# Reordering the start-up work of a linear-attention and ternary-FFN kernel, and moving one intermediate from PSUM to SBUF

**Trace summary.** One profiled execution on the slowest core, in us unless ns is written; L12 is line 12 of the kernel. 1 busy time (PEld: TensorE's weight loads), 2 busy tenths in 40 slices (PEclk: granted clock), 3 DMA queues, 4 the chain that ended last, 5 costly groups with the idle time before them and its releaser, 6 DMA issues.

```text
span 276.0 us, 5389 instructions
## 1 busy us (share of the span) xinstructions
PE 260.1 (94%) x2048; PEld 247.6 (90%) x2048; DVE 226.7 (82%) x409; ACT 151.9 (55%) x229; POOL 140.2 (51%) x98
## 2 busy tenths in 40 slices
PE   8799888889999999999999999999999999999991
PEld 8775787879899999999999999999999999999980
DVE  2898998789997697997867879899978869557983
ACT  4488945765572765654726256547264453423652
POOL 1666876871855535508455355184654335222651
PEclk9999999999999999999999999999999999999998
DMA  6950317173000010000000000000000000100012
GB/s 203 310 191 0 101 61 260 42 243 99 2 0 2 0 40 1 2 0 2 1 0 2 1 2 1 2 0 0 2 0 2 0 2 1 40 0 4 0 38 76
DMA packets 9032, 11.99 MB, mean 43 GB/s; under 512 B 518, under 2 KB 6448, under 8 KB 9008
## 3 DMA queue, kind: packets, MB, share of 16 engines
q1 hardware_dynamic: 8864, 11.53, 12.9%
q10 hardware_dynamic: 144, 0.13, 0.1%
HBM read 10.61 MB, written 1.05 MB: 42 GB/s over the span
## 4 chain that ended last, share of the span: by engine, by line
PE 73%; DVE 12%; issue 5%; ACT 5%; DMA 3%; SPq 1%; POOL 1%; POOLq 0%; DVEq 0%; ACTq 0%
PE ps L418 16%; PE ps L543 15%; PE ps L509 9%; PE ps L511 8%; PE ps L490 7%; PE ps L579 5%; PE ps L528 5%; DMA raw<-wq_t 3%; PE ps L450 3%; PE ps L608 2%; PE ps L515 2%; DVE by_cos L1004 1%; ACT by_sin L720 1%; DVE qf L1064 1%; ACT w_hi L720 1%
## 5 line engine op out<-in xcount | busy, mean ns | idle before, releaser
L1430 POOL TENSOR_TENSOR q_lo<-qf,q_hi 128x512 fp32r<-128x512 f32 x31 | 45.5, 1467 | 41.0 <-ACT q_hi L720 41.0
L1425 POOL TENSOR_TENSOR by_sin<-by_sin,cos_sin 128x1024 f32<-128x1024 f32 x17 | 42.4, 2496 | 33.8 <-ACT by_sin L720 33.8
L720 ACT ACTIVATE by_sin<-ps 64x1024 f32<-64x1024 f32 (+1 forms) x42 | 39.4, 939 | 30.3 <-PE ps L418 29.3
L511 PE MATMUL ps<-state,qf 128*128 128x129 f32 x224 | 43.3, 275 | 0.0
L418 PE MATMUL ps<-xc_lo,w_hi 128*128 128x256 f32 x136 | 38.8, 285 | 2.6 <-issue 2.2
L418 PE MATMUL ps<-xc_hi,w_hi 128*128 128x256 f32 x136 | 38.4, 282 | 0.0
L418 PE MATMUL ps<-xc_hi,w_lo 128*128 128x256 f32 x136 | 38.4, 282 | 0.0
L543 PE MATMUL ps<-wo_hi,at_lo 128*128 128x256 f32 x124 | 35.1, 283 | 3.4 <-DVE at_lo L1108 3.4
L543 PE MATMUL ps<-wo_lo,at_hi 128*128 128x256 f32 x124 | 34.8, 280 | 0.0
L543 PE MATMUL ps<-wo_hi,at_hi 128*128 128x256 f32 x124 | 34.7, 280 | 0.0
L1451 POOL TENSOR_TENSOR w_hi<-by_cos,w_hi 114x256 fp32r<-114x256 f32 (+1 forms) x23 | 16.8, 740 | 34.2 <-ACT w_hi L720 34.1
(11 more groups left out here) (141 smaller groups left out, 702.4 us busy)
## 6 DMA issues: line engine op xcount, KB each, us to landing
raw_ffn<-wo_t SPq DMA_DIRECT2D x4, 512.0 KB, 3.5
raw_ffn<-wq_t SPq DMA_DIRECT2D x3, 512.0 KB, 10.1
raw_ffn<-w_t SPq DMA_DIRECT2D x2, 682.0 KB, 4.9
xt<-x_t SPq DMA_DIRECT2D x4, 256.0 KB, 7.3
cos_sin<-tables SPq DMA_DIRECT2D x4, 256.0 KB, 4.0
x_all<-x_seq SPq DMA_DIRECT2D x1, 1024.0 KB, 6.7
out<-x_all SPq DMA_DIRECT2D x7, 128.0 KB, 1.7
raw_ffn<-w_t SPq DMA_DIRECT2D x1, 570.0 KB
```

The costliest lines, as they stand in the source:

```text
L511: last = nc.tensor.matmul(o, qf[(GROUPS * pair + g) % 2][:, h, c * P:(c + 1) * P], state[:, g, 0:VW], start=False, stop=True)
L720: return nc.scalar.activation(out_ap, in_ap, ACT.Copy)
L1425: nc.gpsimd.tensor_tensor(by_sin[u % 2][:, :, :], by_sin[u % 2][:, :, :], sin, ALU.mult).then_inc(g_sin, 1)
L1430: nc.gpsimd.tensor_tensor(q_lo[n % 2][:, :, :], qf[(GROUPS * pair + g) % 2][:, :, c * P:(c + 1) * P], q_hi[n % 2][:, :, :].bitcast(F32), A ...
```

**Starting point.**

| quantity | before |
|---|---|
| median of 3 runs | 277.96 us (277.85 to 278.98) |
| profiled execution | 277.96 us, span 276.0 us |
| TensorE (PE) busy | 260.1 us (94%) |
| VectorE (DVE) busy | 226.7 us (82%) |
| ScalarE (ACT) busy | 151.9 us (55%) |
| GpSimd (POOL) busy | 140.2 us (51%) |
| mean granted TensorE clock | 0.996 |
| 20 to 30 us: PE, DVE, POOL busy | 9.37, 9.23, 6.88 us |
| 30 to 40 us: PE, DVE, POOL busy | 8.16, 9.97, 9.86 us |
| 60 to 70 us: PE, DVE, POOL busy | 8.46, 9.93, 2.18 us |
| 70 to 80 us: PE, DVE, POOL busy | 9.76, 9.64, 7.56 us |

**Reference program.**

```python
# x: (1, 1024, 256); 16 query heads, 4 key/value heads, head size 128
q, k, v = x @ Wq.T, x @ Wk.T, x @ Wv.T            # split into heads
q = q * cos + rotate_half(q) * sin                 # the same for k
qf, kf = elu(q) + 1, elu(k) + 1                    # k and v repeated for 4 heads
# causal linear attention, per head and position s:
state += kf[s] outer v[s];  z += kf[s]
out[s] = (qf[s] @ state) / (qf[s] @ z + 1e-6)
x = layernorm(x + out @ Wo.T)
w1q, w3q, w2q = ternary(w1), ternary(w3), ternary(w2)   # hidden size 682
x = layernorm(x + (silu(x @ w1q.T) * (x @ w3q.T)) @ w2q.T)
```

**Patch.** The first intermediate of unit 2 goes to by_cos in SBUF for both chunks, and the projection of unit 3 no longer waits for it to be read. ScalarE splits Q2 ahead of the copy of K and copies V of chunk 1 after the exponentials of unit 2. VectorE's times_cos(3) moves in slot 2 from the front to behind split_x(1). The splits of 7, Q1, 8, V and 9 move to later slots or places, and V comes ahead of 9.

```diff
--- before.py
+++ after.py
@@ -143,10 +143,7 @@
             return ps[:, (0, 6, 4)[u] + c, :].rearrange("p (r t) -> p r t", r=REP)
 
         def cos_part(u, c):
-            if u == 2:
-
-                return chunk_ps(0, 1) if c == 0 else by_cos[0][:, :, chunk_of(1)]
-            return chunk_ps(u, c)
+            return chunk_ps(u, c) if u < 2 else by_cos[0][:, :, chunk_of(c)]
 
         def exp_part(u, c):
             return chunk_ps(u, c) if u < 2 else qf[1][:, :, chunk_of(c)]
@@ -273,7 +270,7 @@
         K, Q0, Q1, Q2, V, Q3 = range(6)
         PIECES = [wk_t] + [wq_t[:, g * GW:(g + 1) * GW] for g in range(3)] + [wv_t, wq_t[:, 3 * GW:]]
         SLOT = {K: 0, Q0: 1, V: 2, Q2: 3, Q3: 4, Q1: 5, 6: 6, 7: 3, 8: 4, 9: 5}
-        HIGH = [K, Q0, Q2, Q3, 6, 7, Q1, 8, 9, V]
+        HIGH = [K, Q0, Q2, Q3, 6, 7, Q1, 8, V, 9]
         BY_POOL = [K, Q0, Q2, Q3, Q1, 8, 9]
         BY_DVE = [6, 7, V]
         PIECE_OF_UNIT = [K, Q0, Q1, Q2, Q3]
@@ -403,7 +400,6 @@
                     if u == 3:
                         pe.wait_ge(v_qf, 1)
                         pe.wait_ge(a_v, 2)
-                        pe.wait_ge(v_ro0[2], 1)
                     elif u > 3:
                         pe.wait_ge(v_cos, u)
                 piece = PIECE_OF_UNIT[r]
@@ -887,8 +883,6 @@
                     swap_halves(3)
                 if n == 2:
                     split_x(1)
-                    split_weight(7)
-                    split_weight(Q1)
                 if (n == 2) if pair == 0 else (j == 1):
                     swap_halves(unit(pair, 4))
                 if j == 2 and more:
@@ -900,11 +894,14 @@
                 if j == 6 and more:
                     swap_halves(nxt + 2)
                 if n == 2:
+                    split_weight(7)
+                if n == 3:
+                    split_weight(Q1)
                     split_weight(8)
-                if n == 3:
-                    split_weight(9)
                 if n == 4:
                     split_weight(V)
+                if n == 5:
+                    split_weight(9)
                 if n == 10:
                     sum_weights()
                 if j == 4 and pair == PAIRS - 1:
@@ -941,11 +938,11 @@
             copy_v(0)
             first_k_high(1)
             q_high(1)
+            split_weight(Q2)
             copy_k(0, at_ps)
-            split_weight(Q2)
-            copy_v(1)
             first_exps(2, 0)
             first_exps(2, 1)
+            copy_v(1)
             copy_k(1, ps[:, 7, :])
             for n in range(SLOTS):
                 slot(n)
@@ -1237,8 +1234,6 @@
                 pair, j = divmod(n, 8)
                 nxt = unit(pair + 1, 0)
                 more = pair + 1 < PAIRS
-                if n == 2:
-                    times_cos(3)
                 if n >= 2:
                     split_attn(n - 2)
                 if n:
@@ -1272,14 +1267,16 @@
                         row_variance(pair - 1)
                     else:
                         split_x(1)
+                        times_cos(3)
                         rotated(3)
-                        split_weight(7)
                         times_cos(4)
                 if j == 3:
                     if pair == 0:
                         feature(3)
                     if pair == 0 or not more:
                         rotated(unit(pair, 4))
+                    if pair == 0:
+                        split_weight(7)
                     if more:
                         times_cos(nxt)
                     if pair:
@@ -1465,18 +1462,16 @@
                     split_weight(Q3)
                 if (n == 1) if pair == 0 else (j == 0):
                     times_sin(unit(pair, 3))
-                if n == 2:
-                    split_weight(Q1)
                 if (n == 2) if pair == 0 else (j == 1):
                     times_sin(unit(pair, 4))
-                if n == 2:
-                    split_weight(8)
                 if j == 3 and more:
                     times_sin(nxt)
                 if n == 3:
-                    split_weight(9)
+                    split_weight(Q1)
                 if j == 4 and more:
                     times_sin(nxt + 1)
+                if n in (4, 5):
+                    split_weight(n + 4)
                 if j == 6 and more:
                     times_sin(nxt + 2)
                 if n == 3:
```

**Estimate beforehand.** TensorE was taken to bound the kernel (260 of 276 us busy), with its start-up waits, about 23 to 73 us, deciding. The terms 1.9 - 1.0 + 0.8 = 1.7 us gave 279.7 us, range 277.3 to 281.9.

**After the run.** New time over old: 1.0295, so slower.

The changed kernel takes 286.3 us (median of 4 runs, 285.97 to 288.82) against 278.47 us for the kernel before beside it. The ratio is 1.0295, 95% interval 1.0226 to 1.0366: about 8.2 us slower, and all of it arises between 23 and 81 us.

The account below looks back on a forecast made before the run.

Parts of the forecast that it names:

- the first meeting: Start-up, unit 2: second rotated step behind the 2.71 us Q2 split, ending near 27.9 not 24.96; unit 3's projection 29.1.
- the cost of the late splits of 8 and 9: GpSimd's splits of 8 and 9 move to about 60 to 70 us, where VectorE is busy; blocking costs about 0.8 us.
- the 1 us that a lighter slot 2 was to return: Taking the Q1, 7 and 8 splits out of slot 2 returns about 1 us in slots 3 and 4.
- the start of unit 4's projection: Behind at_lo, normalise, mask, split_x and times_cos(3): starts at 37.6 to 39.4, 0.5 to 2.3 us late, say 1.9.
- The counter-case: VectorE keeps its turn, at_lo frees out_project 1.2 us earlier, lighter slots close waits: 276.2 us; faster by over 0.5%: 0.15.

Follow-up runs that it names:

- the start-up part alone: Kernel before with only unit 2's first intermediate in SBUF, no TensorE wait for it, and ScalarE's new Q2-split and V-copy order: 280.05 us, ratio 1.0049.

**Why the direction was right and the size was wrong.**

The kernel got slower, as forecast, but by 8.2 us (286.3 us, ratio 1.0295, 1.0226 to 1.0366) where 1.7 us had been predicted, and 281.9 us as the upper end.

**The main cause.** VectorE and GpSimd shut each other out when a VectorE operation with two SBUF inputs meets GpSimd work on SBUF. The change put such meetings on the path that TensorE waits for, in two places. The later place, where GpSimd now splits the weight pieces 8 and 9, costs 3.5 us by the traces. With the weight-split moves alone the kernel took 282.18 us (ratio 1.0126), and with these two splits cut to a sixteenth of their columns the changed kernel fell from 1.0295 to 1.0166 of the time before (3.6 us); both times hold some of the clock's share, told below. The other 5 us come from start-up: with the weight splits put back where they were, the kernel took 283.44 us (ratio 1.0179). There a meeting, a chain that the new place of times_cos lays bare and the clock act together, and their shares are not fully parted.

**Right: the first meeting.** The prediction said that the first rotated step of unit 2, once read from SBUF, would use up the gap between two GpSimd operations, so that the second would wait behind the Q2 split until 27.9 us and unit 3's projection would start at 29.1 instead of 27.3. Measured: 27.40 and 29.04 us, and the projection was 2.0 us late in each of the four profiles that had this edit and no filler matmuls. It takes ScalarE's new order as well, as the prediction said: the copy of V, behind the step's exponential, ended that wait at 28.65 us, while GpSimd's Q2 split, which had ended it before, was over at 26.85. The two edits were not run apart. The Trainium skill states the rule of the meeting on the page "SBUF — State Buffer", in the section "SBUF: two separate sides": of a VectorE operation with two SBUF inputs and a GpSimd operation that reads SBUF, the one that starts first holds a shared port pair for its whole instruction, and the other is blocked. The traces agree: such a VectorE operation ended 0.55 us (512 elements) or 1.09 us (1024) after the GpSimd one that held it up, while the form with a PSUM operand stayed at 0.68 us.

**Wrong: the cost of the late splits of 8 and 9, put at 0.8 us.** It was 3.5 us. Of three VectorE steps that follow on each other around slot 4, rotated of unit 6 went from 1.21 to 2.29 us, the split of V from 1.21 to 3.41 and the feature step of unit 6 from 1.77 to 2.74; one neighbour gained 0.73. The rows had all that was needed: each meeting costs what is left of the GpSimd operation, in the kernel before VectorE was busy 9.9 of 10 us there, and GpSimd only 2.2. An idle GpSimd is not free room beside a full VectorE: it let VectorE run unheld.

**Wrong: the 1 us that a lighter slot 2 was to return.** It returned nothing. With the weight-split moves alone, the projection of unit 5 came no earlier (1.5 us late, all of it the clock), and in the changed kernel the lateness stood at 4.8 us there and at 4.9 us in slot 3. Taking splits out of these slots freed VectorE where TensorE wasn't waiting for it: with these moves alone VectorE stood idle for 4.82 us ahead of times_cos of unit 4, until ScalarE's swap of halves, which follows TensorE's own projection of that unit.

**Too small: the start of unit 4's projection, put at 0.5 to 2.3 us late.** It was 4.6 us. The prediction let a chain of 4.0 us (at_lo, normalise, mask, split_x, times_cos) run from the end of the held-up wo_lo split, at the latest from 35.2 us (35.2 + 4.0 is 39.2, or 2.1 us late; its 39.4 is a slip). That split did end there, at 34.84 us, or 35.2 when the two profiles are lined up at the same VectorE step of start-up. Two things were missing. The chain itself is longer: with times_cos moved alone it took 4.2 us (33.00 to 37.22), in the changed kernel 5.0 (36.39 to 41.35), and 5.4 (35.18 to 40.55) where GpSimd's splits of 8 and 9 were cut short, since GpSimd holds up split_x as well, for 1.32 and 1.67 us instead of 0.70. And in the changed kernel at_lo did not follow the wo_lo split: it waited 1.55 us more for ScalarE's at_hi, which stands behind unit 3's projection, late and at the lower clock. In the profile with the cut splits, without that clock, at_lo followed at once, and unit 4's projection was 3.5 us late.

The parts do not add up, either. Moving times_cos behind at_lo alone cost 0.4 us (279.12 us, not clear of zero), since at_lo then came 1.1 us earlier; the start-up part alone cost 1.4 us (280.05 us), since times_cos still ran before at_lo was due. Together they took 5.0 us (283.44). The late projection of unit 3 and the held-up wo_lo split keep at_lo from coming earlier, and then the whole chain is laid bare ahead of TensorE, 5.0 us instead of 2.4 (34.69 to 37.06).

**Not thought of: the clock.** TensorE's granted clock fell to its lower level (1.2 of 2.4 GHz) for a while behind one of the new long waits: 24 matmuls took 4.62 us where 24 of the same form take 2.9 to 3.1 at full clock, about 1.5 us. Ten filler matmuls in the first wait only moved this to the next wait (4.60 us there), and the time stayed at 286.18 us. The Trainium skill tells of these two levels and of a fall after idleness on its page "TensorE: Matmul & The Clock Gate", section "What's actually happening"; the traces agree that each fall in this part of the kernel stood behind a wait of 2.3 to 3.1 us (idle time of TensorE's weight loads). But waits of 2.27, 2.77, 2.78 and 3.15 us in the same places had no fall behind them. Nor is the fall new: of 19 runs of the kernel before beside the experiments, eight had a mean clock of 0.989 to 0.991 and a median of 278.9 us, the others 0.994 to 0.996 and 278.1. All runs of the changed kernel lay at 0.975 to 0.991. The only one of its kind without a fall is a run of the kernel with the filler, at 0.997: it took 283.95 us, against 286.07 to 286.59 in that kernel's other runs. From this we estimate that some 2 us of the 8.2 hang on the clock and about 6 do not; one run is too few to settle it.

**The counter-case**, that VectorE would keep its turn for both rotated steps, did not occur in any of the five profiles with this edit: the second step always waited for GpSimd's split.

**What to carry to other kernels.**

Treat GpSimd's elementwise work on SBUF as time taken from VectorE: before moving such an operation, list the VectorE operations with two SBUF inputs that it will meet, and charge each the rest of GpSimd's duration; put it beside VectorE work with a PSUM operand, or where VectorE waits anyway. An intermediate in PSUM can be worth keeping for that alone. Test the parts of a reordering together as well as alone: an order that hides a step costs little to give up while another wait covers it, and 3 us once that cover is gone.

**What the hardware showed that was not expected.**

- In these traces, when both engines have work waiting, they take turns even if VectorE has two operations back to back. In the changed kernel the second rotated step waited out a GpSimd split of 2.81 us. It works both ways: GpSimd's split of 8, cut to 64 columns, still took 1.30 us while VectorE held a rotated step, and the full split of 9 took 3.36 us in the changed kernel, against 2.42 in the kernel before.
- The lower clock differs between executions of one kernel. The kernel with the weight splits put back took 281.14 us with a mean clock of 0.997 and 283.10 us with 0.987; waits of like length in the same place were followed by a fall in one kernel's profile (2.28 us ahead of out_project, then 0.66 from 35 to 40 us) and not in another's (2.27 us, then 1.00).
